# One chunk conversion moved from ahead of the fourth norm's rows to behind the eighth exponential

### What is the reference?

```python
def reference(x, ctx, mask_q, mask_k, ...):
    x = x + xattn(layernorm(x), ctx, mask_q, mask_k, Wq, bq, Wk, bk, Wv, bv, Wo, bo)  # 32 heads of 16, 8 groups
    x = x + ffn(layernorm(x), w1, w3, w2)              # hidden 1365, ternary weights, silu gate
    h = layernorm(x)                                   # third norm
    a = softmax(einsum('bsd,bse->bde', h, ctx) / sqrt(512), axis=1)
    x = x + einsum('bde,bse->bsd', a, ctx)
    h = layernorm(x)                                   # fourth norm
    p, sel = top_k(softmax(h @ router_w.T), 4)         # 32 experts
    p = p / p.sum(-1)
    for e in range(32):                                # gate_w, up_w (192 x 512), down_w (512 x 192)
        x = x + where(sel == e, p, 0).sum(-1)[:, None] * (silu(h @ gate_w[e].T) * (h @ up_w[e].T)) @ down_w[e].T
    return x
```

### What was edited?

In ScalarE's step, `chunk_high(b, 6)` stands between the exponentials of units 7 and 8. Before, it stood behind those of units 10 and 11, ahead of `rows_high(LN4, ...)`. In the last stage there are no exponentials, so there it comes to stand between `exchange_chunk(b, 6)` and `exchange_chunk(b, 7)`.

```diff
                 channel_high(3)
                 exchange_chunk(b, 6)
             if c_too:
-                exponentials(c, (6, 7, 8, 9))
+                exponentials(c, (6, 7))
+            if back:
+                chunk_high(b, 6)
+            if c_too:
+                exponentials(c, (8, 9))
                 keep_raw(c, 0)
             if back:
                 exchange_chunk(b, 7)
             if c_too:
                 exponentials(c, (10, 11))
             if back:
-                chunk_high(b, 6)
                 rows_high(LN4, 0)
                 rows_high(LN4, 1)
             if c_too:
```

### What does the profiler show before the change?

The page is one execution under the profiler, slowest core; times in us unless marked ns, Lnnn a source line. Parts: engine busy times, 40 slices in busy tenths (PEclk is TensorE's granted clock), DMA queues, the critical chain, the costliest instruction groups (busy, mean ns, idle before and its releaser), DMA issues.

```text
span 1409.1 us, 24377 instructions
## 1 busy us (share of the span) xinstructions
PE 1138.9 (81%) x7838; PEld 665.5 (47%) x7838; DVE 852.7 (61%) x3205; ACT 544.6 (39%) x1004; POOL 642.9 (46%) x680
## 2 busy tenths in 40 slices
PE   3487997997897998898898878852699989999970
PEld 2143753653653653653653633621365556666640
DVE  7877865965965965864873863435354555555542
ACT  2432354354354354345346246231133333333330
POOL 2111543753753753744644654656143444544440
PEclk9578998999999999999999999986799999999995
DMA  8816537836836836835934933976999999888869
GB/s 315 211 37 144 171 112 166 294 111 141 318 110 143 319 107 132 307 100 126 312 103 112 288 107 136 357 279 234 362 291 252 245 244 222 153 150 147 145 97 357
DMA packets 137667, 280.30 MB, mean 199 GB/s; under 512 B 15165, under 2 KB 50693, under 8 KB 137162
## 3 DMA queue, kind: packets, MB, share of 16 engines
q1 hardware_dynamic: 74170, 120.97, 28.8%
q10 hardware_dynamic: 44304, 115.09, 24.3%
q0 software_dynamic: 19072, 42.68, 15.6%
HBM read 174.75 MB, written 117.32 MB: 207 GB/s over the span
## 4 chain that ended last, share of the span: by engine, by line
PE 39%; DVE 22%; DMA 15%; issue 10%; ACT 7%; POOL 4%; ACTq 2%; SPq 1%; DVEq 0%; POOLq 0%
PE bank L1768 9%; DMA acc_dram<-y,index 8%; PE bank L1799 5%; DVE probs L1233 4%; PE bank L1031 4%; PE bank L979 4%; ACT probs L682 2%; PE bank L942 2%; PE bank L1751 2%; PE bank L945 2%; DVE shared L1328 2%; DVE shared L1322 2%; PE bank L1003 2%; PE bank L1140 2%; DMA q_stack<-m_dram 2%
## 5 line engine op out<-in xcount | busy, mean ns | idle before, releaser
L552 POOL TENSOR_TENSOR chunks<-chunks 128x512 f16<-128x512 f32 (+1 forms) x192 | 192.5, 1031 | 75.6 <-ACT chunks L706 75.5
L1768 PE MATMUL bank<-ring,xT 128*128 x1140 | 220.7, 331 | 2.1 <-issue 2.1
L1233 DVE CUSTOM_DVE_ANT_0 probs<-bank,mask_q 128x256 f16<-128x256 f32 x512 | 189.2, 419 | 27.3 <-issue 24.9
L1693 POOL DMA_INDIRECT acc_dram<-y,index x95 | 148.8, 1567 | 29.0 <-issue 28.5
L682 ACT ACTIVATE probs<-bank 128x1024 f32<-128x1024 f32 x128 | 128.4, 1027 | 74.1 <-PE bank L945 65.7
L1768 PEld LDWEIGHTS bank<-ring,xT 128*128 128x128 f16 x1140 | 108.0, 98 | 79.2 <-issue 36.4
L923 PE MATMUL bank<-k_stack,q_stack 65*128 65x256 f16 x512 | 107.7, 295 | 34.8 <-DVE row_max L1233 25.0
L1799 PE MATMUL bank<-ring,hT 128*128 x475 | 119.2, 382 | 0.5 <-DVE hT L1924 0.5
L942 PE MATMUL bank<-mask_k,ident 128*128 128x512 f16 x256 | 101.3, 396 | 18.1 <-DMA q_stack<-m_dram 10.1
L1692 POOL TENSOR_TENSOR last_nothing<-ones 1x1 f16<-1x1 f16 x95 | 20.8, 219 | 189.9 <-ACT y L1721 101.6
L1031 PE MATMUL bank<-late,w1t 128*128 128x256 f16 x704 | 100.1, 291 | 3.3 <-ACT late L730 3.2
(11 more groups left out here) (244 smaller groups left out, 2154.1 us busy)
## 6 DMA issues: line engine op xcount, KB each, us to landing
w_dram<-chunks ACTq DMA_DIRECT2D x66, 640.0 KB, 4.0
ring<-w_dram SPq DMA_DIRECT2D x32, 1280.0 KB, 11.0
x_rows<-xs_dram ACTq DMA_DIRECT2D x95, 264.0 KB, 3.8
chunks<-gu ACTq DMA_DIRECT2D x64, 384.0 KB, 4.8
xs_dram<-zeros_dram SPq DMA_DIRECT2D x8, 1056.0 KB, 14.1
q_stack<-q_dram SPq DMA_DIRECT2D x32, 256.0 KB, 7.3
chunks<-da ACTq DMA_DIRECT2D x32, 256.0 KB, 5.4
chunks<-db ACTq DMA_DIRECT2D x64, 128.0 KB, 5.9
```

The lines of the kernel that those rows point to most:

```text
L552: ins = pool.tensor_tensor(dst, src, high, ALU.subtract)
L1233: last = dve.tensor_tensor_reduce(out=biased_scores[:, 2 * (u % 2) + r], in0=bank[:, 6 + u % 2, r * SEQ:(r + 1) * SEQ], in1=mask_q[:, qt, ...
L1693: pool.indirect_dma_start(out=acc_dram[u % 2], out_offset=bass.IndirectOffsetOnAxis(ap=index[:, u], axis=0), in_=y32[:, u % XBUFS, :], in_ ...
L1768: last = pe.matmul(bank[:, 2 + u % 2, 0:GU], xT[:, u % XBUFS, lp, ft, :], columns(slot, ft // 2, rp, ft % 2 * GU, GU), start=(ft == 0 and ...
```

### What were the times without the change?

| | |
|---|---|
| Time, median of 3 runs | 1418.13 us (1411.54 to 1418.62) |
| Profiled execution, time and span | 1410.85 us, span 1409.1 us |
| Mean granted clock of TensorE | 0.915 of full speed |
| TensorE busy | 1138.9 us (81%) |
| VectorE busy | 852.7 us (61%) |
| GpSimd busy | 642.9 us (46%) |
| ScalarE busy | 544.6 us (39%) |
| Chunk copies on ScalarE, L706 | x192, busy 92.2 us, mean 547 ns, idle before them 19.4 us |
| Exponentials, L682 | x128, busy 128.4 us, mean 1027 ns, idle before them 74.1 us |
| Chunk store, 640 KB; loads, 384 and 256 KB | 4.0; 4.8 and 5.4 us to landing (medians) |
| Chain that ended last, by engine | PE 39%, DVE 22%, DMA 15%, issue 10%, ACT 7%, POOL 4% |

### Faster or slower?

Faster: a run takes 1.2% less time than it did.

| | before | after |
|---|---|---|
| Median of 6 runs | 1418.31 us (1411.54 to 1420.59) | 1398.07 us (1394.88 to 1404.88) |
| Ratio | | 0.9883, 95% interval 0.9854 to 0.9912 |
| Profiled execution, span | 1409.1 us | 1394.5 us |
| Mean granted clock of TensorE | 0.915 | 0.923 |

By the ratio the kernel is 16.6 us faster (12.5 to 20.7 us). The two medians lie 20.2 us apart, the means of the six runs 17.2 us, and the two profiled spans 14.6 us. Instruction counts and the bytes moved are the same.

The account below looks back on a forecast made before the run. The prediction took a chain through ScalarE, working in program order, to bound the kernel when the fourth norm's rows come. Its sum was 1418.13 - 6.6 = 1411.5 us, with zero for the sixth, seventh and last stages; range 1404 to 1419.

Parts of the forecast that it names:

- The copies fit into the gap between the eighth and the ninth exponential for nothing: ScalarE idled 1.57 us there waiting for TensorE; 1.44 us of copies, their loads landed by about 423.5 us, cost nothing.
- 1.33 us in each of the first five stages: Ahead of the fourth norm's row copies on ScalarE: the router chain comes 1.33 us earlier, counted in full, 6.6 us.
- a slower outcome: Loads landing late push the ninth exponential back 1 to 2 us each, TensorE's clock falls: 1427 us; slower: chance 0.07.
- nothing is gained in the sixth and seventh stages: TensorE at half clock sets that point; ScalarE waits 1.88 us for the fourteenth exponential's scores in the sixth: no gain.
- The last stage counts zero: Without exponentials, copies now hold the next exchange back, but the second row copy waits 2.42 us for VectorE anyway: zero.

### Why was the prediction wrong?

The kernel went from 1418.3 to 1398.1 us where 1411.5 with a range of 1404 to 1419 was forecast: the direction held, but the gain was some 16.6 us by the ratio instead of 6.6.

The main cause of the gain is that ScalarE works in order, and three chunk copies stood ahead of the fourth norm's row copies, on the chain to the router's products, and held it up by 1.33 us a stage. TensorE waited for that chain, and the wait also let its clock fall in some of the stages. Putting three unused copies of the same sizes back into that place brought the kernel to 0.9982 (0.9953 to 1.0011) of the time before, though the chunk was still converted early. The Trainium skill, "TensorE: Matmul & The Clock Gate", section "Architectural detail: the array is 16× 32×32, not 1× 128×128", calls ScalarE's queue strictly first in, first out; the traces agree, with the row copies 1.33 us behind the start of whatever stands ahead of them.

Step by step:

- The copies fit into the gap between the eighth and the ninth exponential for nothing: right. Their loads were there, and the ninth exponential still waited 0.25 us for TensorE.
- 1.33 us in each of the first five stages, 6.6 us: right, within 0.3 us. From the first channel maximum to the router's exponentials these stages took 152.9 to 153.0 us in sum in the four traces with copies in the old place, and 146.8 and 146.4 us in the two without, 6.3 us less.
- What failed: the sum priced the wait on TensorE at its length alone. That TensorE's clock falls after idle time was seen in the sixth stage and used only for a slower outcome. The sum put the clock at nothing where the wait gets shorter. But the 1.62 us of idle time ahead of the router's products let the clock fall behind it in some stages, and the stretch from the router's exponentials to the next stage's first tanh then took 25.2 to 27.1 us instead of 22.6 to 23.5.

  Over the first five stages the three traces with the full wait (before, the copies put back, the move in the sixth and seventh stages alone) have 8 such slow stretches in 15 and sums of 121.1, 123.3 and 121.5 us. The two with the change in these stages (the whole change, and the change with the last stage left in its old order) and the one with the wait filled by matmuls have none in 15, and 116.6, 116.3 and 115.6 us: about 5.8 us less. These are one profiled execution of each kernel. Filling the wait in the kernel before, with the copies left where they were, made the whole kernel 0.9972 (0.9948 to 0.9996) of its time, 4.0 us: this kernel lost a part again in the stretches that follow, up to the next first channel maximum, and the kernels with the change did not (266.7 us against 263.3 and 264.1 in sum).

  The two levels are the Trainium skill's too (the same page, "What's actually happening": 1.2 or 2.4 GHz and nothing between); the matmuls of 512 columns agree, with 0.38 and 0.63 us. The Trainium skill's section "A second HAM failure mode: psum-queue depth-cycling" of that page tells of short idle times between groups of matmuls that make the clock go up and down; the trace of the kernel before agrees, where the clock fell in the first stage behind 1.62 us of idle time.
- In part wrong: that nothing is gained in the sixth and seventh stages, since TensorE at half clock sets the scores there. The sum of the two stages from the channel maximum to the router was 65.3, 63.7 and 63.7 us in the traces with the old place, and 61.8, 61.8 and 62.6 with the new: 2.2 us less in the mean. That TensorE at half clock can end last there is right, and it limits the gain: in four of the six new stretches it did, and they took 31.3 us. But it was no fixed state. With copies in the old place it ended last only in the execution that the forecast read (32.7 us a stage); in two other kernels ScalarE's chain did (31.8 to 31.9 us), so that the move saves 0.5 us, and 1.3 us where the clock stays up (30.5 us).
- The last stage counts zero: right as far as the times tell. With that stage in its old order the kernel took 1399.28 us, a ratio of 0.9880 (0.9833 to 0.9927) to before, against 0.9883 with the whole change.

Together 6.3 + 5.8 + 2.2 (rounded terms) are 14.2 us, inside the measured 12.5 to 20.7. The forecast's sum had no clock term with the sign of a gain; the lower end of its range, 1404, lay some 14 us below the time before, and the measured median lies 6 us below that.

What stays open is why the clock falls in some stages and not in others of one execution, behind nearly the same wait: TensorE was idle for 1.62, 2.13 and 1.63 us in the first, fourth and fifth stages of the trace before, which had the fall, and for 1.79 and 1.63 us in the second and third, which had not. Open too is where the 2.4 us between 14.2 and 16.6 lie, if there are any: the stretch from the last router exponentials to the end, mostly the expert layer, which is the same in all six kernels, differs by up to 4.9 us between their traces (440.9 to 445.8 us).

### What carries over to other kernels?

On an engine that works in order, look for idle gaps of the right length ahead of work that the chain needs soon, and move independent work there once its data has landed; read both places from the timeline. Where that shortens a wait of TensorE, price two terms: the length of the wait, and what a clock fall behind it costs in the stages where it happens. Compare the granted clock of like stretches, stage by stage, before taking any one stage's clock as given.

### What did the runs show of the hardware?

- Behind 1.62 us of idle time on TensorE, between scores and the router's products, matmuls of 512 columns went from 0.38 to 0.63 us, some 1.5 to 1.8 us after it was over. With 0.3 us idle on either side of useless matmuls no stretch of the first five stages fell to a clock of 0.80; 8 of 15 with the whole wait had a clock of 0.75 to 0.80.
- Useless work on TensorE, six matmuls in each of five stages, made a kernel slightly faster (0.9972, 0.9948 to 0.9996).
- The fall is not the same in each stage: before, the first, fourth and fifth stages had it and the second and third had not, behind the same instructions and 1.62 to 2.13 us of idle time against 1.79 and 1.63.
- A stretch's mean clock does not tell its time: at 0.95 both, the sixth stage took 31.31 us where the matmuls at the lower clock ended last, and 31.86 where ScalarE's chain did.
